# A fused Mamba and feed-forward block: the scan of batch 0 beside the projections of batch 1, the feed-forward inside tiles 3 to 7, and D off TensorE

**Profiler page.** One profiled execution on the slowest core, in us unless ns is written; L12 is line 12 of the kernel. 1 busy time (PEld: TensorE's weight loads), 2 busy tenths in 40 slices (PEclk: granted clock), 3 DMA queues, 4 the chain that ended last, 5 costly groups with the idle time before them and its releaser, 6 DMA issues.

```text
span 205.4 us, 3976 instructions
## 1 busy us (share of the span) xinstructions
PE 166.4 (81%) x1546; PEld 129.1 (63%) x1546; DVE 142.5 (69%) x245; ACT 99.2 (48%) x199; POOL 77.1 (38%) x87
## 2 busy tenths in 40 slices
PE   0369195998189999993969989799999978959984
PEld 0257173876178898892557677577867746736653
DVE  0799999888988993614875566857678575485531
ACT  3328516399525676657356344462644734135110
POOL 3109678089321223523104235243455332123511
PEclk9999858799859999998587999999999996996999
DMA  6994210000000000000000000001000010000000
GB/s 194 398 394 154 103 58 0 5 19 15 5 0 3 0 0 0 3 0 19 8 5 6 9 0 19 21 2 34 8 19 16 3 33 6 26 0 3 27 29 26
DMA packets 7394, 8.56 MB, mean 42 GB/s; under 512 B 2912, under 2 KB 6048, under 8 KB 7376
## 3 DMA queue, kind: packets, MB, share of 16 engines
q1 hardware_dynamic: 7088, 8.00, 11.1%
q10 hardware_dynamic: 288, 0.32, 0.6%
HBM read 7.07 MB, written 1.25 MB: 40 GB/s over the span
## 4 chain that ended last, share of the span: by engine, by line
PE 58%; DVE 23%; ACT 5%; POOL 5%; issue 4%; DMA 2%; SPq 0%; DVEq 0%; ACTq 0%; POOLq 0%
PE bank L539 9%; PE bank L648 8%; PE bank L494 7%; PE bank L553 5%; PE bank L597 5%; PE bank L619 4%; PE bank L609 4%; PE bank L628 4%; DVE xbc L1065 4%; DVE state L1119 3%; DVE state L1123 3%; PE bank L586 3%; DVE dtA L1050 3%; PE bank L635 2%; DMA x_sb<-in_x 2%
## 5 line engine op out<-in xcount | busy, mean ns | idle before, releaser
L393 POOL TENSOR_TENSOR fuse_lo<-fuse,fuse_hi 128x256 fp32r<-128x256 f32 x24 | 17.6, 735 | 44.5 <-ACT fuse_hi L863 44.5
L1179 DVE TENSOR_TENSOR mix<-bank,btcb 128x512 f32<-128x512 f32 x32 | 21.3, 685 | 18.2 <-ACT bank L887 18.2
L1065 DVE SCALAR_TENSOR_TENSOR xbc<-bank,par,xbc 128x511 f32<-128x511 f32 (+2 forms) x36 | 25.9, 741 | 1.7 <-ACT xbc L803 1.1
L648 PE MATMUL bank<-woT,sz 128*128 128x256 f32 x64 | 17.5, 417 | 8.0 <-DVE state L1123 7.2
L648 PEld LDWEIGHTS bank<-woT,sz 128*128 128x128 f32 x64 | 12.0, 199 | 11.6 <-DVE state L1123 8.3
L539 PE MATMUL bank<-xn_hi,gate_q 128*128 128x256 f32 x48 | 15.2, 336 | 5.1 <-DVE fuse L1156 4.7
L494 PE MATMUL bank<-xn_hi,w_hi 128*128 128x512 f32 x44 | 17.2, 479 | 2.1 <-DVE xn_lo L1042 1.6
L880 ACT ACTIVATE xdiag<-xdt 64x256 f32<-64x256 f32 x28 | 11.6, 416 | 14.9 <-DVE xdt L1100 14.4
L894 ACT ACTIVATE square<-sz 128x512 f32<-128x512 f32 x8 | 5.0, 630 | 28.2 <-DVE sz L1189 28.2
L887 ACT ACTIVATE bank<-bank 128x512 f32<-128x512 f32 x32 | 17.9, 578 | 0.9 <-PE bank L586 0.7
L586 PE MATMUL bank<-at_l,at_s 76*128 76x128 bf16 x128 | 13.7, 240 | 5.5 <-DVE fuse L1156 3.4
(11 more groups left out here) (145 smaller groups left out, 428.7 us busy)
## 6 DMA issues: line engine op xcount, KB each, us to landing
x_sb<-in_x SPq DMA_DIRECT2D x4, 256.0 KB, 7.1
out<-x_sb SPq DMA_DIRECT2D x8, 128.0 KB, 1.7
xbc<-in_gate_w SPq DMA_DIRECT2D x1, 768.0 KB, 7.0
xbc<-in_up_w SPq DMA_DIRECT2D x1, 768.0 KB, 8.9
sz<-in_down_w SPq DMA_DIRECT2D x1, 768.0 KB, 11.5
at_s<-in_seg_s SPq DMA_DIRECT2D x2, 304.0 KB
at_l<-in_seg_l SPq DMA_DIRECT2D x2, 304.0 KB
mix<-in_w_x SPq DMA_DIRECT2D x1, 512.0 KB, 5.5
```

The lines of the kernel that those rows point to most:

```text
L393: pool.tensor_tensor(fuse_lo[:, k % 3, :], fuse[:, k % 3, :], fuse_hi[:, k % 3, :].bitcast(F32), ALU.subtract).then_inc(lo_ready, 1)
L648: last = pe.matmul(to[:, 0:DIM], sz[:, b, m, t * P:(t + 1) * P], woT[:, m, :], start=(m == 0), stop=(m == NM - 1), skip_group_check=True)
L1065: dve.scalar_tensor_tensor(out=xbc[:, b, i, k:S], in0=src[:, 0:S - k], scalar=convw[:, i, TAPS - 1 - k:TAPS - k], in1=xbc[:, b, i, k:S], o ...
L1179: dve.tensor_tensor(mix[:, n % 2, GM * q:GM * (q + 1), :], bank_of("seg", 4 * n + q)[:, :].rearrange("p (g t) -> p g t", g=GM), cb.unsquee ...
```

**Old kernel.**

- time, median of 3 runs: 206.39 us (205.81 to 206.68)
- profiled execution: 207.12 us, span in the profile 205.4 us
- TensorE (PE) busy: 166.4 us, 81% of the span
- VectorE (DVE) busy: 142.5 us, 69%
- ScalarE (ACT) busy: 99.2 us, 48%
- GpSimd (POOL) busy: 77.1 us, 38%
- mean granted clock of TensorE: 0.917 of full speed
- chain that ended last, by engine: PE 58%, DVE 23%, ACT 5%, POOL 5%, issue 4%, DMA 2%

**Computes.**

```python
xn = layernorm(x)
# Mamba: 32 heads of 16, state size 128, inner width 512
z, xBC, dt = split(xn @ W_in.T)                 # 512, 768, 32 columns
xBC = silu(causal_conv(xBC, conv_w) + conv_b)   # 4 taps
xs, B, C = split(xBC)                           # 512, 128, 128
dt = clip(softplus(dt + dt_bias), 0.001, 0.1)
y = chunked_scan(xs, dt, -exp(A_log), B, C)     # within chunks, and from the state before
y = (y + xs * D) * silu(z)
attn = (y * rsqrt(mean(y * y) + eps) * norm_w) @ W_out.T
# feed-forward, weights rounded to float8 e4m3
gate = silu((xn @ q(gate_w)) * gate_scale)      # 256 -> 768
up = (xn @ q(up_w)) * up_scale
ffn = ((gate * up) @ q(down_w)) * down_scale    # 768 -> 256
out = x + attn + ffn
```

**Modification.**

- The eight tiles become nine steps (-1 to 7) of five slots each. Tile 0 starts after the projections of batch 0; convolutions of batch 1 stand in steps -1 to 1 and its gate projections in steps 2 and 3; the 24 feed-forward units stand in steps 3 to 7, with `down` two slots behind `gate_up`.
- The silu of batch 1 is one block on ScalarE at the end of step 2.
- The product with D leaves TensorE (`diag_d` in `within_chunks`). ScalarE multiplies x by D (`d_times_x`), VectorE adds it to y (`add_skip`), and GpSimd multiplies by the gate (`gated`).
- The decay of the state moves from VectorE to GpSimd (`decayed_state`); VectorE only adds.
- All feed-forward units use the tanh form, with one more VectorE instruction each in twelve of them.
- GpSimd rounds the weights in three pieces per pass, and computes the shift of the second layer norm.
- Identity and masks come in by DMA instead of being built on chip; the loads of x for batch 1 stand earlier, and the output weights later.
- The feed-forward's result is added to x after the Mamba result in all tiles but the last.
- The bank plan is new.

```diff
+STEPS = range(-1, 8)
+SLOTS = 5
+UNITS_IN_STEP = {3: (0, 1, 1, 1, 1), 4: (2, 1, 1, 1, 1), 5: (2, 1, 1, 1, 1), 6: (2, 1, 1, 1, 1), 7: (1, 1, 0, 0, 0)}
+CONV_AT = {-4: 0, -2: 1, 0: 2, 3: 3, 6: 4, 8: 5}
+Z_AT = {13: 0, 14: 2, 15: 3}
+Z_ALSO_AT = {13: 1}
...
 BANKS = [
...
+    [("xn_0", 0), ("conv_3", 0)]
+    + [job for n in range(8) for job in (("s", 2 * n + 1), ("y", n)) if job not in (("s", 7), ("s", 15))],
+    [("xn_1", 0), ("dtok", 0), ("csT", 0), ("btcb", 0), ("xtok", 0), ("btcb", 1)]
+    + [job for n in range(8) for job in shared_by_tile(n) if (n, job) != (2, ("btcb", 4))],
+    [("dt", 0), ("xn_0", 1), ("cs", 0), ("dt", 1), ("dtok", 1), ("csT", 1)] + [("out", n) for n in range(8)],
+    [("conv_4", 0), ("xn_1", 1), ("z_3", 0)] + [("seg", 4 * n + q) for n in range(8) for q in (0, 2)]
+    + [("squares", 7)],
+    [("conv_5", 0), ("z_0", 0)] + [("seg", 4 * n + q) for n in range(8) for q in (1, 3)],
+    [("conv_0", 0), ("z_1", 0), ("conv_4", 1), ("conv_1", 1), ("z_0", 1), ("z_3", 1)]
+    + [("gu", k) for k in range(1, 24, 2)],
+    [("conv_1", 0), ("z_2", 0), ("conv_5", 1), ("cs", 1), ("conv_2", 1), ("z_1", 1)]
+    + [("gu", k) for k in range(0, 24, 2)],
+    [("conv_2", 0), ("conv_0", 1), ("conv_3", 1), ("z_2", 1)] + [("down", h) for h in range(4)],
 ]
...
@@ gpsimd
+            def scaled_mean():
+                pool.wait_ge(mean_ready, 1)
+                pool.wait_ge(rstd_ready, 2)
+                pool.tensor_tensor(shift[:, :], minus_mean[:, :], rstd[:, :], ALU.mult).then_inc(shift_ready, 1)
...
             def round_weights(i, nat, q, arrived):
...
-                pool.tensor_tensor(nat, nat, magic[i % 2], ALU.add).then_inc(added, 1)
-                pool.wait_ge(added, i + 1)
-                pool.tensor_tensor(q[:, :, :].rearrange("p k i -> p (k i)"), nat, magic[i % 2],
-                                   ALU.subtract).then_inc(ffn_q_ready, 1)
+                for n in range(PIECES):
+                    cols = slice(n * width, (n + 1) * width)
+                    pool.tensor_tensor(nat[:, cols], nat[:, cols], magic[i % 2][:, cols], ALU.add).then_inc(added, 1)
+                for n in range(PIECES):
+                    cols = slice(n * width, (n + 1) * width)
+                    pool.wait_ge(added, i * PIECES + n + 1)
+                    pool.tensor_tensor(q[:, cols], nat[:, cols], magic[i % 2][:, cols],
+                                       ALU.subtract).then_inc(ffn_q_ready, 1)
...
+            def decayed_state(c):
+
+                b = c // NC
+                pool.wait_ge(decays_ready, 3 * (b + 1))
+                pool.wait_ge(state_ready, states_before(c))
+                pool.tensor_tensor(decayed[:, c % 2, :].rearrange("p (h q) -> p h q", q=HP),
+                                   state[:, c % 3, :].rearrange("p (h q) -> p h q", q=HP),
+                                   by_head(decay_all[:, b, c % NC, :], [P, H, HP]), ALU.mult).then_inc(state_scaled, 1)
+
+            def gated(n):
+
+                b, t = divmod(n, NT)
+                cols = slice(t * P, (t + 1) * P)
+                pool.wait_ge(skip_added, n + 1)
+                pool.wait_ge(sz_ready, NM * (b + 1))
+                pool.tensor_tensor(sz[:, b, :, cols], skipped[:, n % 2, :, :], sz[:, b, :, cols],
+                                   ALU.mult).then_inc(y_ready, 1)
...
@@ tensor
             def within_chunks(n):
                 b, t = divmod(n, NT)
                 to = claim("y", n)
-                if n == 0:
-                    pe.wait_ge(diag_ready, NM)
-                for m in range(NM):
-
-                    pe.matmul(to[:, m * P:(m + 1) * P], diag_d[:, m, :], xbc[:, b, m, t * P:(t + 1) * P],
-                              start=(m == 0), stop=False, skip_group_check=True)
...
+            tokens_of_b(0)
+            for n in STEPS:
+                first = n * SLOTS
+                if n + 1 == NT:
+                    pe.wait_ge(silu_done, 2 * NV)
+                    tokens_of_b(NT)
+                if n + 1 < NN:
+                    segments(n + 1, 0)
+                slot(first)
+                if n >= 0:
+                    chunk_states(n)
+                if n + 1 < NN:
+                    segments(n + 1, 1)
+                slot(first + 1)
+                if n == 0:
+                    turn_dt(1)
+                if n + 1 < NN:
+                    turn_tokens(n + 1)
+                if n > 0:
+                    out_projection(n - 1)
+                if n + 1 < NN:
+                    segments(n + 1, 2)
+                slot(first + 2)
+                if n + 2 < NN and n + 2 != NT:
+                    tokens_of_b(n + 2)
+                if n > 0:
+                    sum_of_squares(n - 1)
+                if n + 1 < NN:
+                    segments(n + 1, 3)
+                slot(first + 3)
+                if n >= 0:
+                    from_states(n)
+                slot(first + 4)
+                if n == 0:
+                    sums_of_da(1)
+                if n >= 0:
+                    within_chunks(n)
+                    turn_inter(n)
             out_projection(NN - 1)
...
@@ scalar
+            def d_times_x(n):
...
                 for m in range(NM):
+                    act.activation(skipped[:, n % 2, m, :], xbc[:, b, m, cols], ACT.Copy,
+                                   scale=dcol[:, m:m + 1]).then_inc(skip_ready, 1)
...
+                slot(first + 4)
+                if n + 2 == NT:
+                    for i in range(NV):
+                        silu_conv(i, 1)
+                    for i in range(NM):
+                        silu_z(i, 1)
...
@@ vector
             def next_state(c):
...
-                    dve.wait_ge(state_ready, n)
-                    dve.tensor_tensor(new.rearrange("p (h q) -> p h q", q=HP),
-                                      state[:, c % 3, :].rearrange("p (h q) -> p h q", q=HP),
-                                      by_head(decay_all[:, b, c % NC, :], [P, H, HP]), ALU.mult).then_inc(state_scaled, 1)
                     dve.wait_ge(state_scaled, n - b)
-                    dve.tensor_tensor(new, new, src[:, :], ALU.add).then_inc(state_ready, 1)
+                    dve.tensor_tensor(new, decayed[:, c % 2, :], src[:, :], ALU.add).then_inc(state_ready, 1)
...
+            def add_skip(n):
+
                 src = wait_filled(dve, "y", n)
...
+                dve.wait_ge(skip_ready, NM * (n + 1))
+                at = skipped[:, n % 2, :, :].rearrange("p m l -> p (m l)")
+                dve.tensor_tensor(at, src[:, :], at, ALU.add).then_inc(skip_added, 1)
```

More of the change, by code:

```diff
@@ new lines, with units, shared_by_tile @@
+STEPS = range(-1, 8)
[4 more added lines that the diff above has]
+Z_ALSO_AT = {13: 1}
+def units(at):
+    before = [UNITS_IN_STEP.get(n, (0,) * SLOTS)[s] for n in STEPS for s in range(SLOTS) if n * SLOTS + s < at]
+    n, s = divmod(at, SLOTS)
+    return range(sum(before), sum(before) + UNITS_IN_STEP.get(n, (0,) * SLOTS)[s])
+def shared_by_tile(n):
+    jobs = [("btcb", 4)] if n == 3 else []
+    jobs += [("s", 2 * n), ("xtok", n + 1), ("btcb", n + 2), ("inter", n)]
+    return [job for job in jobs if job[1] < 8 or job[0] == "s"]
@@ L417, in zero_inter, with slot @@
                 pool.memset(inter[0:LC, b * NT % 2, :], 0.0).then_inc(inter_zero, 1)
+            def slot(at):
+                for k in units(at - 1):
+                    fuse_low(k)
+                for k in units(at - 4):
+                    if k % NI == NI - 1:
+                        add_ffn(2 * (k // NI))
+                        add_ffn(2 * (k // NI) + 1)
             reciprocal_std(0)
@@ L674, in dt_projection, with slot @@
                 in_projection("dt", b, 2 * HID + 2 * NS + H - P)
-            pe.wait_ge(ident_ready, 1)
+            def slot(at):
+                if at in CONV_AT:
+                    convolved(CONV_AT[at], 1)
+                if at in Z_AT:
+                    in_projection(f"z_{Z_AT[at]}", 1, Z_AT[at] * P)
+                if at in Z_ALSO_AT:
+                    in_projection(f"z_{Z_ALSO_AT[at]}", 1, Z_ALSO_AT[at] * P)
+                for k in units(at):
+                    gate_up(k)
+                for k in units(at - 2):
+                    down(k)
+            pe.wait_ge(const_in, 16)
             turn_xn(0)
@@ L894, in squares, with slot @@
                 act.activation(square[:, :, :], sz[:, b, :, t * P:(t + 1) * P], ACT.Square).then_inc(square_ready, 1)
+            def slot(at):
+                if at in CONV_AT:
+                    last_tap(CONV_AT[at], 1)
+                for k in units(at - 1):
+                    fuse_high(k)
+                for k in units(at):
+                    gate(k)
             weights_high("bcdt")
@@ L1282, in _ @@
                 if n + 1 < NN:
                     mix_tile(n + 1, 0)
+                if n == 1:
+                    cs_remainder(1)
+                slot(first)
+                if n >= 0:
+                    next_state(2 * n)
+                if n + 1 < NN:
```

(21 more changed lines are left out.)

460 lines of the change are left out of this document (147 added, 313 removed).

**Outcome.** Slower: a run takes 5.9% more time than it did.

| | before | after |
|---|---|---|
| time, median of 4 runs | 206.1 us (205.07 to 206.68) | 218.0 us (217.33 to 219.78) |
| span of the profiled execution | 205.4 us | 217.5 us |
| TensorE busy / idle | 166.4 / 39.0 us | 165.7 / 51.8 us |
| VectorE, ScalarE, GpSimd busy | 142.5, 99.2, 77.1 us | 130.8, 110.0, 97.9 us |
| mean granted clock of TensorE | 0.917 | 0.882 |

The ratio to the kernel before is 1.059, with a 95% interval of 1.054 to 1.065: slower by 12 us, where 194 us had been forecast. TensorE has 8.7 us of products less, yet is busy for only 0.8 us less, and it is idle for 12.9 us more. The products that are left took longer: 165.7 us where the forecast had counted 157.7. The lower clock, 0.882 of full speed on the mean against 0.917, accounts for some 6 of these 8 us by an estimate (157.7 times 0.917 / 0.882 is 164).

What follows compares the result with a forecast made beforehand. The prediction took TensorE to bound the kernel (busy 166.43 of 205.40 us). Taking off 8.7 us leaves 157.7 us of work; with 36 us idle that gives 194 us, between 185 and 204.

Steps and rivals of the forecast that it cites:

- The product with D counted as a gain of 8.7 us: In each of eight tiles TensorE loses 1.09 us, 8.7 us in all, to engines that are half idle, leaving 157.7 us.
- Steps 0 to 2 at 12 us each: Until tile 3, projections of batch 1 stand beside the scan: VectorE about 11 us of work a step, TensorE about 12.
- In tiles 3 to 6 TensorE is full: In tiles 3 to 6 TensorE has work all the time, apart from the idle time named at joins.
- The idle time, 36 us by the forecast: Over the whole kernel, TensorE's idle time goes from 39.0 to 36 us.
- the 30 or so that were allowed up to tile 0: TensorE idle before tile 0: 8.7 us in the first ten microseconds, about 21 us past the start.
- The block of silus of batch 1, put at 4 us: Where the silu block of batch 1 holds tile 4, TensorE is idle for 4 us.
- about 1 us had been allowed for joins: At the joins other than the one before tile 4, TensorE is idle for 1 us.
- tile 7 and the end against 2: At the end of the kernel, TensorE is idle for 2 us.
- Six microseconds back in the preparation: In the preparation, where VectorE leads, shorter rounding pieces and the shift on GpSimd should give 6 us back.
- The way to a slower kernel that was named: Tile 0 can't start before about 70 us, added GpSimd and ScalarE steps hold TensorE 2 us a tile: 210 us; slower 0.08.

**Why the prediction was wrong.**

The forecast was 194 us, between 185 and 204; measured were 218.0. The main cause is the part that the forecast counted as its one sure gain: the product with D taken off TensorE.

**The product with D counted as a gain of 8.7 us.** This is the step that failed. The forecast took 1.09 us a tile off TensorE, called ScalarE and GpSimd half idle, and gave their new work no price. The work did leave TensorE. But put alone into the kernel before, this part took the time from 206.2 to 218.6 us (ratio 1.060, 1.056 to 1.065), and taken alone out of the changed kernel it brought 218.0 down to 207.5 us. So it costs 12.4 us in the one kernel and 10.5 in the other, where 8.7 us of gain had been counted: some 19 of the 24 us by which the forecast missed. All the rest of the change together makes 1.4 us of difference at most, in either order. The forecast's own sum without this part, 166.4 us of work and 36 of idle time, gives 202.4 us, and 207.5 were measured: the other 5 us of the miss.

**Why it costs.** ScalarE, VectorE and GpSimd each take their work in program order. The four products (1.28 us a tile) stood on ScalarE ahead of the B tokens and of an exponential that a mixing on VectorE waited for; VectorE's feed-forward results stood behind that mixing, and TensorE waited for those. With the products moved to the end of the step, and nothing else changed, the time fell by 6.7 us to 211.4. In the profiles tiles 4 to 6 got 6.7 us shorter together: TensorE's wait for the feed-forward's results fell from 5.8 to 3.6 us there, and its products took 50.6 us instead of 55.1, at the full clock. The gating on GpSimd (1.28 us instead of 0.69 on VectorE) stood ahead of squares and output projection; moved to VectorE alone it gave 5.1 us. With both moves the kernel took 206.8 us with D still off TensorE. In the kernel before, the part costs by one thing more: the decays of the state, which are on VectorE there, ran beside the new gating on GpSimd and took 1.13 us on the mean instead of 0.75, 4.5 us over all twelve. That an engine is busy for half of the time says nothing of what stands in its queue at the moment when another waits.

**The clock.** The idle time of TensorE in each of tiles 4 to 6 was followed by a stretch at the lower of its two levels (1.2 instead of 2.4 GHz), as two parts of tile 4 show:

```profile
145.00:150.00 5.00, 3.22 (x30) 2.56 (x29) 3.90 (x10) 3.43 (x11) 3.34 (x5) 0.93 0.04 7
150.00:155.50 5.50, 5.50 (x86) 3.65 (x86) 1.78 (x4) 0.72 (x2) 2.09 (x3) 0.75 0.17 53
```

TensorE is idle for 1.8 of the first 5 us, and then fully busy at 0.75 of its clock. The Trainium skill, page "TensorE: Matmul & The Clock Gate", section "A second HAM failure mode: psum-queue depth-cycling", says that frequent short idle spells between groups of products make the clock swing between its levels; by that, the trace agrees, with no single wait in these tiles over 2.2 us. Products of the same size as those with D, added to the changed kernel as filler, left these waits as they were and held the clock at 1.00 in tiles 4 and 5 (0.92 in tile 6), but the kernel took 220.2 us. So the clock can be bought with work, at about its price. What helped was to shorten the waits: with D back on TensorE tiles 4 to 6 ran at 1.00 and took 18.8, 18.8 and 18.5 us instead of 20.8, 20.8 and 20.5, though TensorE had 1.09 us more to do in each. The forecast had no term for the clock. Against the kernel before, TensorE was idle for 12.9 us more and the products left took 7.9 us longer than counted; the forecast had 3 us less idle time and nothing for the other.

**Steps 0 to 2 at 12 us each.** The forecast added up each engine's work in a step (11 us on VectorE, 12 on TensorE) and took the larger sum as the step's length. Tile 1 took 20.9 us and tile 2 14.4. The sums were nearly right (11.5 us on VectorE and 13.8 on TensorE in tile 1) and the rule was not. With D on TensorE, the taps of the batch 1 convolutions one slot later, and its running sums at the end of the step before, the same work, with the products with D besides, took 12.6 and 14.4 us, and the whole kernel 202.9 us. What had cost the time, then, was above all the order in the queues: VectorE ahead of taps whose projection was not done, ScalarE ahead of squares that waited for the gating, while what TensorE needed stood behind. Nor was it that nothing filled the waits. Feed-forward units put into these steps lengthened tile 1 from 20.9 to 25.6 us and moved the total by 0.7 us, to 217.3.

**"In tiles 3 to 6 TensorE is full".** Nearly: in tile 4 it was busy for 18.6 of 20.8 us, and for 17.1 of 18.6 us once the products with D stood at the end of the step and the clock stayed at 1.00. With the gating on VectorE as well the tile took 17.9 us.

**The idle time, 36 us by the forecast and 51.8 measured.** (Its terms add up to 36.7.) Up to the first segment sums of tile 0 it was 24.3 us, less than the 30 or so that were allowed up to tile 0. The block of silus of batch 1, put at 4 us, left TensorE idle for 2.0 us at most, which is all of its idle time in tile 3. The excess came behind: 12.9 us from the segment sums of tile 0 to the end of tile 1, 7.0 in tiles 4 to 6, where only about 1 us had been allowed for joins, and 5.7 in tile 7 and the end against 2.

**Six microseconds back in the preparation.** Right in the mechanism only. VectorE's time steps, one of which had taken 5.80 us beside GpSimd's work, take 1.33 to 1.39 us now, and with the rounding put back into one piece those of batch 1 took 3.61 and 3.54. But that kernel took 219.2 us against 218.0, with intervals that overlap, so the pieces gave 1.2 us or nothing. And TensorE's idle time up to 53 us grew from 19.4 us (53 less 33.6 busy) to 24.0 (53 less 29.0), with 4.6 us less work standing there.

**The way to a slower kernel that was named** (new steps on GpSimd and ScalarE hold TensorE by 2 us a tile, 210 us, with tile 0 late) had the right mechanism and, for tiles 4 to 6, the right size: 2.0 us each. It was given a chance of 0.08. Tile 0 wasn't later than the 70 us that it named (segment sums at 53.2 us, chunk states at 67.8); a long tile 1 and a longer end took its place.

**What stays open.** From its first segment sums to its end tile 0 takes 26 to 30 us in every version that leaves the feed-forward out of these steps, and none of the runs says which wait holds it. With the four moves in the queues (products with D late, gating on VectorE, taps later, sums of batch 1 earlier; 205.0 us) filler on TensorE raised the clock from 0.81 to 0.89 over steps -1 to 2 and left the time at 204.9 us: tiles 1 and 2 got 2.9 us shorter and tile 0 2.7 us longer. What a higher clock would be worth without the filler's own work isn't shown. Nor is it shown why D off TensorE is still 2 us slower with its hops moved (205.0 against 202.9 us); the two kernels also differ in VectorE's work. The profiles say where: in tiles 3 to 6 D off TensorE is the faster one, by 0.9 us a tile (17.9 against 18.8 in tile 4), but tiles 1 and 2 take 33.2 us instead of 27.0, at clocks of 0.90 and 0.80 instead of 1.00, and the end is 1.7 us longer. A version with D off TensorE in the late tiles alone was not tried.

**What to carry to other kernels.**

Work moved off the busiest engine is priced by the queue it joins, not by that engine's busy share: look at what stands behind it in program order, and put it where nothing does. Here 1.3 us a tile in the wrong place of ScalarE's queue cost 6.7 us, which came back when it was moved to the end of the step. Before a rewrite with many parts, put its "free" part alone into the old kernel: that one run (218.6 against 206.2 us) would have shown a loss as large as that of the whole change.

**What the runs showed of the hardware.**

- An elementwise product of 128x512 on VectorE with both inputs in SBUF took 1.53 to 1.55 us beside the gating on GpSimd (1.28 us) and 0.69 us without it. Likewise in the preparation of the changed kernel, a 32x512 product on VectorE with one number per row took 3.54 us beside GpSimd's rounding in 1536 columns (3.50 us), 1.38 us with the rounding in pieces of 512 columns, and 0.48 us when no rounding ran.
- The same gating of 128x512 took 1.28 us on GpSimd and 0.69 to 0.71 us on VectorE.
- TensorE's clock fell to its lower level in each of tiles 4 to 6 (0.92 of full speed granted over a tile) though none of its waits there was longer than 2.2 us; with D back on TensorE, and the waits at 1.4 us at most, it stayed at 1.00. Filler products beside the same 2.2 us waits held it at 1.00 in two of the three tiles, and the kernel was no faster (220.2 against 218.0 us).
- Filler in the early steps (0.81 to 0.89 over 64 us) and at the end (0.72 to 0.98) raised the clock and brought no time: 204.9 and 205.1 against 205.0 us.
